# The start-up of a layer of attention and experts laid out by sections, with the first batch normalised alone

**Trace summary.** One profiled execution on the slowest core, in us unless ns is written; L12 is line 12 of the kernel. 1 busy time (PEld: TensorE's weight loads), 2 busy tenths in 40 slices (PEclk: granted clock), 3 DMA queues, 4 the chain that ended last, 5 costly groups with the idle time before them and its releaser, 6 DMA issues.

```text
span 630.7 us, 14567 instructions
## 1 busy us (share of the span) xinstructions
PE 583.9 (93%) x4808; PEld 387.2 (61%) x4808; DVE 309.1 (49%) x589; ACT 441.2 (70%) x578; POOL 232.5 (37%) x499
## 2 busy tenths in 40 slices
PE   1577789799999999999999999999999999999996
PEld 1444355567666676766676666667676766666665
DVE  8999484444353544435444534454354445343514
ACT  1376777387886868686878868686868778686841
POOL 7445323233334333333333333333333333333420
PEclk9796889799999999999999999999999999999999
DMA  7642153155555362644545543626445455535322
GB/s 225 196 139 100 38 140 116 59 156 168 152 152 161 88 221 59 201 121 140 164 152 152 166 148 99 213 63 208 107 150 156 150 152 170 149 108 200 74 61 63
DMA packets 68033, 87.28 MB, mean 138 GB/s; under 512 B 10736, under 2 KB 36592, under 8 KB 67440
## 3 DMA queue, kind: packets, MB, share of 16 engines
q1 hardware_dynamic: 68016, 87.06, 45.6%
HBM read 27.14 MB, written 9.57 MB: 58 GB/s over the span
## 4 chain that ended last, share of the span: by engine, by line
PE 80%; DVE 8%; issue 6%; ACT 5%; ACTq 0%; DVEq 0%
PE ps_av L881 24%; PE ps_s L853 15%; PE ps_x L895 12%; PE ps_x L833 9%; PE ps_x L835 7%; PE ps_x L834 7%; PE ps_x L902 3%; PE ps_x L913 2%; ACT wts L390 2%; DVE stat L553 2%; ACT sil L407 1%; PE ps_x L810 1%; DVE qk_parts L598 1%; DVE num L585 1%; DVE q_stack L774 1%
## 5 line engine op out<-in xcount | busy, mean ns | idle before, releaser
L390 ACT ACTIVATE wts<-ps_s 128x1024 f32<-128x1024 f32 x320 | 311.7, 1024 | 65.9 <-PE ps_s L853 63.7
L306 POOL TENSOR_SCALAR_AFFINE_SELECT wts<-wts 128x256 f32<-128x256 f32 x256 | 108.0, 446 | 159.1 <-ACT wts L390 159.0
L881 PE MATMUL ps_av<-wts,v_padded 128*32 128x512 f32 (+3 forms) x2048 | 155.3, 445 | 0.8 <-ACT raw_sums L397 0.8
L606 DVE TENSOR_TENSOR hid<-ps_x,sil 128x512 f32<-128x512 f32 x80 | 55.3, 691 | 159.3 <-PE ps_x L835 93.4
L853 PE MATMUL ps_s<-q_stack,k_stack 64*128 64x512 f32 (+3 forms) x1024 | 124.3, 350 | 9.5 <-DMA k_stack<-qk_parts 5.9
L853 PEld LDWEIGHTS ps_s<-q_stack,k_stack 64*128 64x128 f32 x1024 | 79.9, 188 | 67.7 <-issue 38.5
L302 POOL TENSOR_SCALAR_AFFINE_SELECT wts<-wts 128x256 f32<-128x256 f32 x128 | 55.0, 430 | 148.3 <-ACT wts L390 148.0
L881 PEld LDWEIGHTS ps_av<-wts,v_padded 128*32 128x32 f32 x2048 | 58.3, 111 | 76.0 <-issue 67.7
L895 PE MATMUL ps_x<-wd,hid 128*128 128x128 f32 x640 | 79.7, 281 | 6.5 <-issue 4.5
L397 ACT ACTIVATE raw_sums<-ps_av 128x512 f32<-128x512 f32 x64 | 38.4, 600 | 66.5 <-PE ps_av L881 66.5
L895 PEld LDWEIGHTS ps_x<-wd,hid 128*128 128x128 f32 x640 | 76.1, 194 | 12.6 <-issue 11.5
(11 more groups left out here) (128 smaller groups left out, 493.6 us busy)
## 6 DMA issues: line engine op xcount, KB each, us to landing
q_stack<-qk_parts SPq DMA_DIRECT2D x96, 256.0 KB, 2.5
k_stack<-qk_parts SPq DMA_DIRECT2D x96, 256.0 KB, 2.6
chosen<-choices SPq DMA_DIRECT2D x32, 256.0 KB, 4.0
sums<-raw_sums SPq DMA_DIRECT2D x64, 72.0 KB
xres<-in_x SPq DMA_DIRECT2D x16, 256.0 KB, 2.9
num<-sums SPq DMA_DIRECT2D x16, 256.0 KB, 3.3
rec<-recip SPq DMA_DIRECT2D x16, 256.0 KB, 3.3
out<-y SPq DMA_DIRECT2D x16, 256.0 KB, 2.3
```

What stands on the lines that cost most here:

```text
L306: nc.gpsimd.affine_select(out=v, in_=v, pattern=[[0, 2], [1, P]], **keep).then_inc(masked, 1)
L390: nc.scalar.activation(wts[:, g % 2, j, :], ps_s[:, u % 2, :], ACT.Square, bias=1.0, scale=0.25).then_inc(squares_ready, 1)
L606: nc.vector.tensor_tensor(hid[:, j, :], B_U[j][:], sil[:, j % 2, :], ALU.mult).then_inc(hid_ready, 1)
L881: last = nc.tensor.matmul(ps_av[32 * j:32 * j + VW, key * P:S], vp[:, key, g * GROUP + j, :], w, start=(n == 0), stop=(n == 3))
```

**Starting point.**

| what | value |
| --- | --- |
| time, median of 3 runs | 629.64 us (629.25 to 630.97) |
| the profiled execution's own time | 632.72 us |
| its span in the trace | 630.7 us |
| busy: TensorE, its weight loads | 583.9 us (93%), 387.2 us (61%) |
| busy: ScalarE, VectorE, GpSimd | 441.2, 309.1, 232.5 us (70%, 49%, 37%) |
| TensorE busy from 0 to 40 us, in steps of 10 us | 0.00, 7.00, 3.75, 8.79 us |
| VectorE busy in the same steps | 7.71, 9.83, 9.44, 10.00 us |
| TensorE busy from 40 to 120 us, in steps of 10 us | 4.95, 9.31, 7.92, 7.91, 7.57, 10.00, 9.04, 5.46 us |
| VectorE busy in the same steps | 9.45, 9.73, 3.13, 6.29, 9.45, 5.72, 4.23, 5.17 us |
| granted TensorE clock from 20 to 120 us, in the same steps | 0.69, 0.80, 0.89, 0.60, 1.00, 0.83, 0.83, 1.00, 1.00, 0.66 |

**Reference program.**

```python
x = L0_attn_hidden_states                      # [16, 512, 128]
xn = _layernorm(x)
x = x + attention(xn, Wq, Wk, Wv, Wo) + experts(xn, ...)

# attention: 16 heads, 16 features for q and k, 8 for v
q, k = feature_map(xn @ Wq), feature_map(xn @ Wk)   # [1, x/2, x*x/(sqrt(2)*4)]
qk = tril(q @ k^T)                                  # = tril of (1 + q.k/4)^2 / 2 + 1/2
out = (qk @ v) / (sum(q * cumsum(k)) + 1e-9) @ Wo

# experts: 8, of which each token takes the best 2, and a shared one
scores = sigmoid(xn @ gate_w.T + lb_bias)
topw, topi = top_k(scores, 2);  topw = topw / (topw.sum(-1) + 1e-8)
for e in range(8):
    wmean = (topw * (topi == e)).sum() / max((topi == e).sum(), 1)   # over all tokens
    out += where(token chose e, mlp_e(xn) * wmean, 0)
out += mlp_shared(xn)
```

**Modification.**

- Tokens are loaded and normalised in four groups of batches (0; 1 to 3; 4 to 7; 8 to 15) in place of three (0 and 1; 2 to 7; 8 to 15), and batch by batch in place of pairs. VectorE normalises all four tiles of a batch; GpSimd none.
- In the prologue only batch 0 is normalised. ScalarE clears the key stack and casts the first weights; VectorE splits the first transposed tokens straight out of PSUM; the values of batch 0 are computed there. TensorE runs matmuls of ones, whose results nobody reads: four before its first transposes and two before the first scores.
- The weights of the experts are loaded later, into the upper part of `raw_sums`, and GpSimd splits them in four pieces between its masks.
- What lies beside the units of iteration 0 is listed section by section. The four projections of batch 1 come in sections 1 and 2.
- The second half of the routing moves from the end of iteration 0 into iteration 1, where VectorE's order is written out by itself; choices and mean weights also move there.

```diff
-X_GROUPS = ((0, 1), (1, 4), (4, PAIRS))                     # pairs of batches
+X_GROUPS = ((0, 1), (1, 4), (4, 8), (8, NB))                # batches
+W_PIECES = 4
...
 # SyncE
             x_load(0)
-            sp.dma_start(w_raw[:, 0:GATE], w_in[:, 0:GATE]).then_inc(wp_in, 16)
-            x_load(1)
-            for dst, src in ((wr_s[:, 0:E], w_route), (bias_s[:], ...), (w_raw[:, GATE:WCOLS], ...), (wv_s[:], w_v),
-                             (wo_s[:], w_o), (wd_s[:], w_down)):
+            sp.dma_start(w_raw, w_in[:, 0:GATE]).then_inc(wp_in, 16)
+            for dst, src in ((wr_s[:, 0:E], w_route), (bias_s[:], ...), (wv_s[:], w_v)):
+                sp.dma_start(dst, src).then_inc(w_in_sem, 16)
+            x_load(1)
+            x_load(2)
...
             stacks(0, 0)
-            x_load(2)
+            for dst, src in ((w_raw_late, w_in[:, GATE:WCOLS]), (wo_s[:], w_o), (wd_s[:], w_down)):
+                sp.dma_start(dst, src).then_inc(late_in, 16)
+            x_load(3)
...
 # GpSimd
-            for u in range(-2, SLOTS):
-                if u >= 0:
-                    mask(0, u)
-                if u + 2 in PAIR_SLOT:
-                    normalise(PAIR_SLOT.index(u + 2))
+            for u in range(SLOTS):
+                mask(0, u)
+                if u == 1:
+                    pool.wait_ge(qk_ps, 4)
+                    split_x(1, xb_hi, xb_lo, xb_hi_ready, xb_ready, 2)
+                if u in (5, 7, 9, 11):
+                    split_weights((u - 5) // 2)
+                if u == 13:
+                    split_x(0, xa_hi, xa_lo, xa_hi_ready, xa_ready, 1)
...
 # ScalarE, beside iteration 0
+                if k == 0:
+                    transposed(1)
+                elif k == 1:
+                    transposed(2)
+                    transposed(3)
+                    qk_hi(1, 0)
+                    root(2)
+                elif k == 2:
+                    qk_hi(1, 1)
...
+                elif k == 5:
+                    quad_out(1)
+                    root(3)
...
+                elif k == 9:
+                    logits_out(2)
+                    quad_out(3)
+                    sums_out_of_psum(0, 2)
+                    logits_out(3)
+                    sigmoids(1)
...
+            act.wait_ge(const_step, 1)
+            nc.scalar.activation(k_st[:].rearrange("p k s -> p (k s)"),
+                                 wr_s[:, E:E + 1].to_broadcast([P, HEAD_PAIRS * S]), ACT.Copy).then_inc(stacks_zero, 1)
             root(0)
+            act.wait_ge(wp_in, 16)
+            nc.scalar.activation(w_hi[:, 0:GATE], w_raw, ACT.Copy).then_inc(wp_hi, 1)
+            act.wait_ge(xb_ready, 1)
             transposed(0)
             for t in range(4):
                 qk_hi(0, t)
+            v_out(0)
             root(1)
...
 # VectorE
+            def normalise(b):
+                if b >= 4:
+                    dve.wait_ge(xt_ready, b - 3)
+                for c in range(NC):
+                    row = b * NC + c
+                    nc.vector.tensor_scalar(xn[b % 4][:, c, :], xnT[:, row * D:row * D + D], mean[:, row:row + 1],
+                                            rstd[:, row:row + 1], ALU.subtract, ALU.mult).then_inc(xn_ready, 1)
...
+            def first_tokens():
+                nc.vector.memset(q_st[:].bitcast(fp32), 0.0).then_inc(stacks_zero, 1)
+                dve.wait_ge(x_in[0], 16)
+                statistics(0)
+                mean_and_rstd(0)
+                normalise(0)
+                dve.wait_ge(wp_hi, 1)
+                nc.vector.tensor_tensor(w_lo[:, 0:GATE], ...).then_inc(wp_split, 1)
+                split_first_x()
+                token_counts()
+                dve.wait_ge(x_in[1], 16)
+                statistics(1)
+                for t in range(4):
+                    qk_lo(0, t)
+                statistics(2)
+                statistics(3)
+                mean_and_rstd(1)
+
+            def other_tokens():
+                normalise(1)
+                normalise(2)
+                normalise(3)
+                dve.wait_ge(x_in[2], 16)
+                for b in range(*X_GROUPS[2]):
+                    statistics(b)
+                mean_and_rstd(2)
+                qk_lo(1, 0)
+                normalise(4)
+                qk_lo(1, 1)
+                normalise(5)
+                qk_lo(1, 2)
+                qk_lo(1, 3)
+                normalise(6)
+                normalise(7)
+                dve.wait_ge(x_in[3], 16)
+                for b in range(*X_GROUPS[3]):
+                    statistics(b)
+                mean_and_rstd(3)
+                for b in range(8, 12):
+                    normalise(b)
+                add_route_bias(0)
+                for b in range(12, NB):
+                    normalise(b)
+                routing(0)
+                add_route_bias(1)
+
+            def first_experts(f):
+                routing(1)
+                dve.wait_ge(vt_ps, f + 1)
+                nc.vector.tensor_tensor_scan(cum[:], ones[:], B_VT[:], 0.0, ALU.mult, ALU.add).then_inc(cum_ready, 1)
+                hidden(f, 0)
+                dve.wait_ge(qk_ps, 4 * 2)
+                split_x(2, xb_hi, xb_lo, xb_hi_ready, xb_ready)
+                route_weights(0)
+                route_weights(1)
+                for j in range(1, TILES - 1):
+                    hidden(f, j)
+                mean_weights()
+                weigh_down()
+                for j in range(TILES - 2):
+                    mask_hidden(f, j)
...
 # TensorE, beside iteration 0
+                if k == 0:
+                    transpose_batch(1)
+                elif k == 1:
+                    transpose_batch(2)
+                    transpose_batch(3)
+                    projection(0)
+                elif k == 2:
+                    projection(1)
+                    projection(2)
+                    projection(3)
+                elif k == 3:
+                    pe.wait_ge(qk_lo_ready, 4 + 3)
+                    transpose_batch(4)
+                    transpose_batch(5)
+                    routing_logits(0)
+                elif k == 4:
+                    weighted(i, 0)
+                    transpose_logits(0)
+                    transpose_batch(6)
+                    transpose_batch(7)
+                elif k == 5:
+                    routing_logits(1)
+                elif k == 6:
+                    transpose_logits(1)
+                    weighted(i, 1)
+                    transpose_batch(8)
+                elif k == 7:
+                    transpose_batch(9)
+                    transpose_batch(10)
+                    transpose_batch(11)
+                elif k == 8:
+                    transpose_batch(12)
+                    transpose_batch(13)
+                    routing_logits(2)
+                    transpose_batch(14)
+                    transpose_batch(15)
+                elif k == 9:
+                    transpose_logits(2)
+                    pe.wait_ge(xnT_ready, NB - 1)
+                    routing_logits(3)
+                    weighted(i, 2)
+                    transpose_logits(3)
...
-            transpose_pair(0)
+            pe.wait_ge(ones_ready, 1)
+            warm(4)
+            pe.wait_ge(consts, 3)
+            transpose_batch(0)
             pe.wait_ge(wp_split, 1)
             pe.wait_ge(xb_ready, 1)
             for t in range(4):
                 project_tile(0, t)
+            pe.wait_ge(w_in_sem, 16 * 3)
+            pe.wait_ge(xnT_ready, 1)
+            for c in range(NC):
+                last = nc.tensor.matmul(B_V[:, c * P:(c + 1) * P], xnT[:, c * P:(c + 1) * P], wv_s[:], start=True, stop=True)
+            last.then_inc(v_ps, 1)
+            warm(2)
```

More of the change, by code:

```diff
@@ L174, in tile_bank, with rows_of_group @@
                 return ps_s[:, t // 2, (t % 2) * S:(t % 2 + 1) * S]
+            if isinstance(b, int) and b == 1:
+                return (ps_x[2], ps_x[0], ps_x[1], ps_x[2])[t][:]
             return B_P[t][:]
-        def group_of(k):
-            return next(g for g, (k0, k1) in enumerate(X_GROUPS) if k0 <= k < k1)
+        def rows_of_group(g):
+            return slice(NC * X_GROUPS[g][0], NC * X_GROUPS[g][1])
         def rows_of(t, b):
@@ L330, in split_x, with split_weights @@
                                         ALU.subtract).then_inc(lo_sem, 1)
[L332 to L341, removed]
+            def split_weights(p):
+                if p == 0:
+                    pool.wait_ge(late_in, 16 * 3)
+                n = 2 * HID // W_PIECES
+                cols, part = slice(GATE + p * n, GATE + (p + 1) * n), w_raw_late[:, p * n:(p + 1) * n]
+                nc.gpsimd.tensor_copy(w_hi[:, cols], part).then_inc(w_split_hi, 1)
+                pool.wait_ge(w_split_hi, p + 1)
+                nc.gpsimd.tensor_tensor(w_lo[:, cols], part, w_hi[:, cols].bitcast(fp32),
+                                        ALU.subtract).then_inc(w_split, 1)
             def iteration(i):
@@ L453, in section_of @@
                     silu(f, 0)
```

(80 more changed lines are left out.)

251 lines of the change are left out of this document (99 added, 152 removed).

**Effect.** The edit saved 1.6% of the run time.

The changed kernel takes 620.5 us (median of 4, 619.27 to 620.68) against 629.62 us before (median of 4, 629.25 to 630.97): 9.1 us less, a ratio of 0.984 with a 95% interval of 0.982 to 0.986. The profiled execution before took 632.72 us, 3.1 us over its median, the one after 620.37 us; a difference of two moments in the two traces therefore holds some 3 us that the medians do not have.

A forecast was written before the change was run, and what follows sets the result against it. The prediction took the start-up, not TensorE's work, as the bound: 6 to 10 us from prologue and iteration 0 plus 4 to 7 us from iteration 1, together 10 to 17 us, giving 615.5 us, range 608 to 623 us.

The forecast's parts named there:

- That the start-up and not TensorE's work is the limit, and that all of the gain lies ahead of iteration 2: Whole kernel: start-up bounds it; about 32 us to be had in the first two iterations, other 14 iterations untouched.
- The first scores 4 us earlier: Prologue: VectorE treats one batch, not two, and a weight cast and the values copy leave the chain; 4 us won.
- VectorE ends its batches near 65 us and iteration 1 begins at 71 to 76 us: Iteration 0: VectorE stays the limit, from about 23 us to near 65 us; 6 to 10 us won, prologue's 4 included.
- Taking GpSimd's quarter of the tiles costs VectorE 7 us: Iteration 0: VectorE also normalises GpSimd's share of the tiles, losing 7 us of the gain.
- priced a tile at 0.46 us: Iteration 0: 60 tiles to normalise on VectorE at 0.46 us each are 27 us.
- Iteration 1 falls from 45 to 38 to 41 us: Iteration 1: 45 us becomes 38 to 41 us, so 4 to 7 us back.
- The wait ahead of the down projections: Iteration 1: expert weights scaled before the down projections need them, removing the 2.5 us wait and slow stretch round it.
- VectorE full in iteration 1: Iteration 1: VectorE still full with half of the routing, hence 38 to 41 us.
- the sum of 14 us: Whole kernel: prologue and iteration 0 with iteration 1, together given as 10 to 17 us, for 615.5 us.
- 4 to 7: Iteration 1: us won by earlier scaling of the expert weights.
- 6 to 10 had been forecast: Prologue and iteration 0: 6 to 10 us won, the 4 us of earlier first scores included.

**Why the forecast had the direction and the range, and one step wrong.**

The main cause of the 9.1 us is the start-up: the first scores, and the transfers of the stacks behind them, come some 6 us earlier (20.18 in place of 26.46 us in the profiles), in a kernel whose iteration 0 passes a delay of them on in full. With VectorE's work begun 4.4 us later in the changed kernel, the first scores came 4.7 us later and the time rose by 4.6 us, from 620.5 to 625.06 us; that is half of the gain taken back by this alone. At that rate the 6.3 us are worth some 6 us of the 9.1, an estimate. A delay of VectorE alone, behind the first scores, was not passed on: with GpSimd's former load given back to the changed kernel, VectorE was 2.3 us late in iteration 0, the first scores were not (20.17 us), and the time was 620.69 us.

The head start was not shown to be enough without the rest of the change. Given to the kernel before alone, by moving GpSimd's work out of the prologue, it brought the first scores forward by 3.9 us and the time by nothing measurable (ratio 0.999, 0.997 to 1.000; at a better place 0.998, 0.996 to 1.000), and VectorE, slowed by the moved work, kept only 1.2 and 2.1 us of it at the last normalised tile. The later places of the transposes and logits alone brought nothing either (0.999, 0.997 to 1.001). How much of the remaining 3 us belongs to which piece of the new order was not separated, and the changed prologue with the old order of iteration 0 was not run.

- *That the start-up and not TensorE's work is the limit, and that all of the gain lies ahead of iteration 2:* right. Iteration 2 and the last copy of the sums both moved by the same 12.0 us in the profiles.
- *The first scores 4 us earlier:* too small, 6.3 us. The forecast counted one batch in place of two, a cast and a copy. It left out that VectorE had been held up by GpSimd: splitting the first batch took 1.63 us beside a GpSimd subtraction and 0.69 us without it, a copy of 512 columns 1.47 and 0.42 us, an integer operation on 64 columns 2.91 and 0.19 us. With this work of GpSimd moved away, the first scores of the kernel before came 3.9 us earlier; given back to the changed kernel, whose split reads PSUM, it did not delay them. So the two causes overlap, and the 6.3 us were not split between them.
- *VectorE ends its batches near 65 us and iteration 1 begins at 71 to 76 us:* better than that, 61.9 and 68.6 us. From the last normalised tile to the first scores of iteration 1 it is 6.7 us, where it was 23.2 us before: with the transposes spread over the sections only the last section is left by then. But VectorE is the limit only in the second part of iteration 0. With 3.7 us of statistics taken from it, it waited 3.1 us for ScalarE's root, and the time was 619.88 us, not told apart from 620.5. With the second half of the stacks issued ahead of the large loads the kernel took 617.72 us, 2.8 us less.
- *Taking GpSimd's quarter of the tiles costs VectorE 7 us:* too much. Three tiles of each of the 16 batches took VectorE 19.8 us beside GpSimd's share (the sum of the timeline's rows), four tiles without it take 22.6 us, so it cost 2.8 us. The forecast priced a tile at 0.46 us, from a row with GpSimd at work beside it; without GpSimd a tile took 0.35 us.
- *Iteration 1 falls from 45 to 38 to 41 us:* this step failed. It took 46.1 us, against 47.2 us between the same two moments before. The wait ahead of the down projections did go, as forecast (on TensorE it was 4.54 us, of which the forecast's row had the last 2.5); a new one of 4.45 us came in its place, for the second expert's hidden tile. VectorE makes that tile only behind both halves of the route weights, 7.3 us of work from 78.9 to 86.2 us. The forecast had VectorE full in iteration 1 and took the sum of its work for the limit; VectorE was busy for 32.4 of the 46.1 us, and what counted was what stands ahead of the operation that TensorE waits for. With this one tile put between the two halves the iteration took 39.8 us, as forecast, and the kernel 614.65 us, 5.9 us less than the change as it is.

So the sum of 14 us was 5 us too large, nearly all of it in iteration 1, which gave back 1.1 us and not 4 to 7. The prologue and iteration 0 gave 10.9 us in the profiles, and some 8 us without the 3.1 us by which the profiled execution before was over its median, where 6 to 10 had been forecast. That the time fell into the range all the same is in part luck: the range was wide, 608 to 623 us, and the first scores, 2.3 us better than forecast, covered a part of what iteration 1 did not give. The matmuls of ones were not part of the forecast's sum, rightly: without them the kernel took 620.9 us.

**What to carry to other kernels.**

In a start-up where every engine waits for the others in a fixed order, what is won at its front reaches the end only if nothing later spends it; so look for the next operation that stands beside a moved one, and take the head start away again to see what it is worth. For each wait of the busiest engine ask what stands ahead of the one operation that ends it, not whether the other engine's work fits in: an engine that was busy 32 of 46 us cost 5.9 us by the place of one operation. Here the large loads that nobody needed yet belonged behind the small transfers that a later section waited for (617.72 against 620.5 us).

**What the runs showed of the hardware.**

- VectorE beside GpSimd: an integer operation on 64 columns lasted 2.91 us beside a subtraction of 2.98 us on GpSimd, and 0.19 us without it. The split of the first batch was slowed from 0.69 to 1.63 us when it read its two operands from SBUF, and not at all (0.69 us beside a GpSimd subtraction) when one came from PSUM; the statistics of 32 tiles took 6.27 us with a GpSimd subtraction of 2.92 us beside them and 6.27 us without it. The Trainium skill, page "SBUF — State Buffer", section "Who interferes with whom", says that a VectorE instruction with two SBUF inputs contends with a GpSimd instruction that reads SBUF, and that one with at most one SBUF input, outside the two-port modes, does not; the trace agrees on each of these (1.63 against 0.69 us, and 6.27 us both times). The integer operation, the copy and three normalised tiles (3.18 us beside GpSimd's copies and subtractions, where others took 1.0 to 1.4 us) take one full tile as input and were slowed too; no row shows in which mode they ran.
- The clock of the start varies from run to run without any change to it. With the same matmuls of ones ahead of them the twelve projection matmuls of batch 0 ran about half at the lower of the two levels, 1.2 GHz, in the changed kernel's profile (0.43 us apart up to 14.3 us, then about 0.24 us), all twelve in the run with GpSimd's load, and none in the run with the stacks first. The Trainium skill, page "TensorE: Matmul & The Clock Gate", section "Part 1: The HAM clock gate (the "warmup" mystery)", says that the number of slow matmuls at a kernel's start differs from run to run; the trace agrees. The times differ too: the kernel before ranged from 627.10 to 632.73 us over 13 runs of one comparison, at granted clocks of 0.973 to 0.978 over the whole run, the changed one from 619.27 to 620.68 us over 4.
- Small transfers issued behind a large one on SyncE's queue were held at their issue: three stack transfers took 8.31 us to issue behind the load of the last eight batches, 6.17 us behind the same load in the kernel before, and 1.87 us ahead of it.
